# Selective scan: part of the input products as matmuls with diagonal matrices, and another spread of the table rebuilding

**Trace summary.** The page is one execution under the profiler, slowest core; times in us unless marked ns, Lnnn a source line. Parts: engine busy times, 40 slices in busy tenths (PEclk is TensorE's granted clock), DMA queues, the critical chain, the costliest instruction groups (busy, mean ns, idle before and its releaser), DMA issues. The chain is left out here.

```text
span 2397.2 us, 36580 instructions
## 1 busy us (share of the span) xinstructions
PE 1997.1 (83%) x12491; PEld 1505.2 (63%) x12491; DVE 1421.8 (59%) x3331; ACT 1146.3 (48%) x3024; POOL 827.5 (35%) x692
## 2 busy tenths in 40 slices
PE   6899999999998699777775688767699999978992
PEld 5688878878876477322225465445478878756771
DVE  3344444444446562999996655444399998974135
ACT  3555655655666542755643301133166666662221
POOL 4533343343230142467660100010355555544202
PEclk9899999999999899698998788876899999988996
DMA  2100010010000410000001500004300000014385
GB/s 93 44 19 27 22 41 27 18 45 27 19 18 1 155 40 14 1 0 1 0 1 36 193 3 2 3 25 178 104 1 1 1 1 2 1 42 185 129 252 173
DMA packets 38699, 116.57 MB, mean 49 GB/s; under 512 B 5698, under 2 KB 6722, under 8 KB 34034
## 3 DMA queue, kind: packets, MB, share of 16 engines
q1 hardware_dynamic: 35956, 105.84, 12.8%
q0 software_dynamic: 2560, 8.39, 1.1%
HBM read 90.62 MB, written 23.59 MB: 48 GB/s over the span
## 5 line engine op out<-in xcount | busy, mean ns | idle before, releaser
L746 DVE TENSOR_TENSOR gqa_out_t_lo<-bank,gqa_out_t_hi 128x256 fp32r<-128x256 f32 x128 | 54.3, 425 | 306.4 <-ACT gqa_out_t_hi L648 306.4
L1262 PE MATMUL bank<-ssm_read_out,ident 128*128 128x512 f32 x256 | 157.4, 708 | 64.6 <-POOL ssm_read_out L1360 53.8
L1360 POOL TENSOR_TENSOR ssm_read_out<-ssm_state,ssm_c_row 128x512 f32<-128x512 f32 x128 | 167.1, 1306 | 96.0 <-DVE ssm_state L1461 92.3
L634 ACT ACTIVATE gqa_scores<-gqa_scores,gqa_denominators 128x128 f32<-128x128 f32 (+1 forms) x256 | 102.7, 448 | 145.9 <-DVE gqa_denominators L738 145.9
L264 PE MATMUL bank<-ident,branch 128*128 128x128 f32 x256 | 56.1, 401 | 126.5 <-ACT branch L239 126.2
L1461 DVE TENSOR_TENSOR_SCAN ssm_state<-ssm_decay,bank 128x512 f32<-128x512 f32 x128 | 155.4, 1214 | 2.2 <-ACT ssm_decay L1344 1.6
L405 POOL TENSOR_TENSOR gqa_q_sq<-gqa_q_t 128x512 f32<-128x512 f32 x64 | 66.5, 1040 | 249.4 <-ACT gqa_q_t L603 246.7
L2358 POOL TENSOR_TENSOR mla_queries_t<-mla_queries_t,mla_rotated 64x256 f32<-64x256 f32 x128 | 92.6, 724 | 167.2 <-DVE mla_rotated L2403 167.2
L1262 PEld LDWEIGHTS bank<-ssm_read_out,ident 128*128 128x128 f32 x256 | 45.7, 211 | 140.6 <-POOL ssm_read_out L1360 116.1
L264 PEld LDWEIGHTS bank<-ident,branch 128*128 128x128 f32 x256 | 48.0, 212 | 135.0 <-ACT branch L239 124.2
L2272 PE MATMUL bank<-mla_w_value_out,mla_out_t 128*128 128x512 f32 x256 | 130.8, 594 | 0.0
(11 more groups left out here) (429 smaller groups left out, 6407.7 us busy)
## 6 DMA issues: line engine op xcount, KB each, us to landing
gqa_weights<-in_Wqkv SPq DMA_DIRECT2D x8, 1536.0 KB, 6.7
gqa_weights<-in_Wo SPq DMA_DIRECT2D x8, 1024.0 KB, 4.8
moe_experts<-in_w SPq DMA_DIRECT2D x16, 512.0 KB, 10.9
moe_by_slot<-mix_zero SPq DMA_DIRECT2D x31, 256.0 KB, 7.7
moe_tile_rows<-moe_by_slot SPq DMA_DIRECT2D x31, 256.0 KB, 3.7
moe_tile_down<-in_down SPq DMA_DIRECT2D x31, 256.0 KB, 3.2
moe_results<-moe_tile_out SPq DMA_DIRECT2D x31, 256.0 KB, 3.5
mla_w_out<-in_w_out SPq DMA_DIRECT2D x4, 1024.0 KB, 6.4
```

What stands on the lines that cost most here:

```text
L634: ins = nc.scalar.activation(p, p, ACT.Copy, scale=den[:, u % 3, i:i + 1])
L1262: nc.tensor.matmul(bank[Y + i][:], ident[:], hc[:, u % READS, :], start=(n == 0), stop=(n == STATES - 1)).then_inc(S["y_mm"], 1)
L1360: nc.gpsimd.tensor_tensor(hc[:, u % READS, :], hs[:, u % SCANS, :], c_row[:, (u // 2) % CS, :], ALU.mult).then_inc(S["read"], 1)
```

**Old kernel.**

- time, median of 3: 2400.26 us (2399.46 to 2406.18)
- profiled execution: its own time, its span: 2399.01 us, 2397.2 us
- busy over the span: TensorE matmul, VectorE, ScalarE, GpSimd: 83%, 59%, 48%, 35%
- stage of the scan, 960 to 1240 us: VectorE busy: 257.4 of 280 us
- scan instructions (L1461), all: 155.4 us, 1214 ns each
- reads by GpSimd (L1360), all: 167.1 us, 1306 ns each
- additions over states by TensorE (L1262), all: 157.4 us

**Task.**

```python
# third block: x is (4, 256, 512)
A = -jnp.exp(A_log)                                  # (512, 16)
xp = jnp.einsum('bld,rd->blr', x, x_proj_w)
dt_in, B, C = xp[..., :16], xp[..., 16:32], xp[..., 32:]
dt = jax.nn.softplus(jnp.einsum('blr,dr->bld', dt_in, dt_proj_w) + dt_proj_b)
dA = jnp.exp(dt[..., None] * A)
dBx = dt[..., None] * B[:, :, None, :] * x[..., None]
def step(h, inp):
    dA_t, dBx_t, C_t = inp
    h = dA_t * h + dBx_t
    return h, jnp.einsum('bdn,bn->bd', h, C_t)
_, ys = jax.lax.scan(step, h0, ...)                  # over the 256 tokens
y = jnp.moveaxis(ys, 0, 1) + D * x
# second block: (x @ gate.T) * (x @ up.T) @ down.T with int8 weights and a scale per row
```

**Change tried.** In pairs 2 and 3 the drive of every even unit (chunk 0 of the pair) comes from TensorE: the transposed dt*x (four blocks of 128 tokens) is the stationary operand and a diagonal matrix with the block's B values the moving one, four matmuls per unit. The diagonals for all 16 states are written by ScalarE during pairs 0 and 1; B is copied and transposed at the start. The transposition of dt*x goes through PSUM and ScalarE once per pair. The additions over states are issued one unit later in TensorE's order. The two logarithms of the softplus follow each other directly, and the slots of dt and dt*x on VectorE are moved. In the feed-forward, turns 1 to 9 of the table rebuilding keep two picks each, the tenth block gets none, and the eleventh gets the remaining ten (before: two per block, and the last six after the eleventh).

```diff
@@ -850,7 +850,6 @@
...
                            [branch[:, t, :] for t in range(NT // 2, NT)], sb("lut_arm", [P, C])[:])
-        TURNS = -(-table.TOTAL // 2)
         block = ctx.enter_context(nc.Block())
...
@@ -934,11 +933,10 @@
...
                     act.wait_ge(S["u_cast"], KC)
-                if n < IC:
+                if n < table.LAST - 1:
                     table.leaves(act, n + 1)
                 if n == IC - 1:
-                    for turn in range(IC + 1, TURNS + 1):
-                        table.leaves(act, turn)
+                    table.leaves(act, table.LAST)
...
@@ -959,11 +957,10 @@
...
                     table.find_bits(dve)
-                if n < IC:
+                if n < table.LAST - 1:
                     table.picks(dve, n + 1)
                 if n == IC - 1:
-                    for turn in range(IC + 1, TURNS + 1):
-                        table.picks(dve, turn)
+                    table.picks(dve, table.LAST)
                 if n == NH2 * IC - 1:
...
@@ -984,6 +981,7 @@
...
     TOTAL = KC * len(PICKS)
+    LAST = 10
     LAST_READ = {j: n + 1 for n, (_, j, _) in enumerate(PICKS)}
...
@@ -1026,11 +1024,13 @@
...
     def picks_by(self, turn):
-        return max(0, min(self.TOTAL, 2 * turn))
+        return max(0, min(self.TOTAL, 2 * turn) if turn < self.LAST else self.TOTAL)
...
-        done, ahead = self.picks_by(turn), self.picks_by(turn + 1)
+        if turn >= self.LAST:
+            return KC * self.LEAVES
+        done, ahead = self.picks_by(turn), min(self.TOTAL, 2 * turn + 2)
         o, n = divmod(max(0, ahead - 1), self.PER)
...
@@ -1150,9 +1150,9 @@
...
               13: ("minus", 0), 14: ("exp", 1), 15: ("out", 0), 16: ("plus", 1), 17: ("minus", 1), 18: ("out", 1),
-              19: ("ln", 0), 20: ("ln", 1)}
+              20: ("ln", 0)}
     POOL_AT = {11: ("fix", 0), 13: ("fixed", 0), 17: ("fix", 1), 19: ("fixed", 1)}
-    DVE_AT = {22: ("dt", 0), 24: ("dt", 1), 28: ("dtx", 0), 30: ("dtx", 1)}
+    DVE_AT = {22: ("dt", 0), 23: ("dtx", 0), 25: ("dt", 1), 29: ("dtx", 1)}
     with ExitStack() as ctx:
...
@@ -1160,7 +1160,10 @@
...
         x_t = sb("x_t", [P, KC, TOKENS])
-        xp_dt = sb("xp_dt", [RANK, TOKENS])
+        xp_dt = sb("xp_dt_and_b", [RANK + STATES, TOKENS])
+        b_t = sb("b_t", [P, HALF // P, RANK + STATES])
+        diag = sb("b_diagonal", [P, STATES, HALF // P, P])
+        dtx_t = sb("dt_x_t", [P, 2, HALF // P, P])
         xp = sb("xp_hi_and_lo", [ROWS, TOKENS], FP32R)
...
@@ -1174,7 +1177,7 @@
...
             "minus", "ln", "fix", "fixed", "dt", "dtx", "x_t_dve", "x_t_pool", "around", "b_mm", "c_mm", "c_row", "decay",
-            "drive", "scan", "read", "y_mm", "y", "y_tr", "y_copied")}
+            "drive", "scan", "read", "y_mm", "y", "y_tr", "y_copied", "b_tr", "b_t", "diag", "dtx_tr", "dtx_t", "pe_drive")}
         block = ctx.enter_context(nc.Block())
...
@@ -1182,6 +1185,16 @@
...
             return 2 * (q % 2) + i
+        DTX_T_AT = 28
+        FIRST_BY_PE = UNITS // 2
+        def drives(u):
+            return u + 1 if u < FIRST_BY_PE else FIRST_BY_PE + (u - FIRST_BY_PE + 1) // 2
+        def by_block(ap):
+            return ap.rearrange("p (b m) -> p b m", m=P)
...
@@ -1208,14 +1221,42 @@
...
                 nc.tensor.matmul(bank[into][:], dtw[:, chunk(q, i) * P:(chunk(q, i) + 1) * P],
-                                 xp_dt[:, tok(half)], start=True, stop=True).then_inc(S["z_mm"], 1)
+                                 xp_dt[0:RANK, tok(half)], start=True, stop=True).then_inc(S["z_mm"], 1)
+            def turn_b():
+                pe.wait_ge(S["xp_dt"], 2)
+                for b in range(HALF // P):
+                    at = HALF + b * P
+                    ins = nc.tensor.transpose(bank[DRIVE][:, b * 32:(b + 1) * 32], xp_dt[:, at:at + P],
+                                              ident[0:32, 0:32])
+                ins.then_inc(S["b_tr"], 1)
+            def turn_dtx(q):
+                pe.wait_ge(S["dtx"], 2 * q + 1)
+                pe.wait_ge(S["y_copied"], 2 * (q - 1))
+                for b in range(HALF // P):
+                    ins = nc.tensor.transpose(bank[Z][:, b * P:(b + 1) * P], dtx[:, q % 2, 0, b * P:(b + 1) * P], ident[:])
+                ins.then_inc(S["dtx_tr"], 1)
+            def drive(v):
+                q, r = divmod(v, PER_PAIR)
+                n = r // 2
+                pe.wait_ge(S["dtx_t"], q - 1)
+                pe.wait_ge(S["diag"], n + 1)
+                pe.wait_ge(S["scan"], v - 1)
+                for b in range(HALF // P):
+                    ins = nc.tensor.matmul(bank[DRIVE][:, b * P:(b + 1) * P], dtx_t[:, q % 2, b, :],
+                                           diag[:, n, b, :], start=True, stop=True)
+                ins.then_inc(S["pe_drive"], 1)
...
                 else:
-                    pe.wait_ge(S["drive"], 2 * (j - 1))
+                    pe.wait_ge(S["drive"], drives(2 * j - 3))
                 nc.tensor.matmul(bank[B + j % 2][:], sel[:, n:n + 1].broadcast_to([ROWS, P]), xp[:, tok(half)], start=True,
...
@@ -1223,6 +1264,8 @@
...
                     pe.wait_ge(S["c_row"], j)
+                if j == 1:
+                    pe.wait_ge(S["xp_lo"], 2)
                 nc.tensor.matmul(bank[CB][:], sel[:, STATES + n:STATES + n + 1].broadcast_to([ROWS, P]), xp[:, tok(half)], start=True,
...
@@ -1243,12 +1286,27 @@
...
             rows_in(1)
+            turn_b()
             pe.wait_ge(E["sel_r"], 1)
...
             rows(1)
+            def add_up(u):
+                q, r = divmod(u, PER_PAIR)
+                n, i = divmod(r, 2)
+                if q and n == 0:
+                    pe.wait_ge(S["y"], 2 * (q - 1) + i + 1)
+                pe.wait_ge(S["read"], u + 1)
+                nc.tensor.matmul(bank[Y + i][:], ident[:], hc[:, u % READS, :], start=(n == 0),
+                                 stop=(n == STATES - 1)).then_inc(S["y_mm"], 1)
             for u in range(UNITS):
                 q, r = divmod(u, PER_PAIR)
-                n, i = divmod(r, 2)
+                i = r % 2
+                if r == DTX_T_AT and 2 <= q + 1 < PAIRS:
+                    turn_dtx(q + 1)
+                if i == 0 and FIRST_BY_PE <= u + 2 < UNITS:
+                    drive(u + 2)
                 if i == 0 and u // 2 + 2 < UNITS // 2:
...
@@ -1256,11 +1314,9 @@
...
                     out(q - 1, half_pair)
-                if q and n == 0:
-                    pe.wait_ge(S["y"], 2 * (q - 1) + i + 1)
-                pe.wait_ge(S["read"], u + 1)
-                nc.tensor.matmul(bank[Y + i][:], ident[:], hc[:, u % READS, :], start=(n == 0),
-                                 stop=(n == STATES - 1)).then_inc(S["y_mm"], 1)
+                if u:
+                    add_up(u - 1)
+            add_up(UNITS - 1)
             for i in range(2):
...
@@ -1271,7 +1327,8 @@
...
                 act.wait_ge(S["xp_mm"], half + 1)
-                nc.scalar.activation(xp_dt[:, tok(half)], bank[B + half][0:RANK, :], ACT.Copy).then_inc(S["xp_dt"], 1)
+                nc.scalar.activation(xp_dt[:, tok(half)], bank[B + half][0:RANK + STATES, :],
+                                     ACT.Copy).then_inc(S["xp_dt"], 1)
                 nc.scalar.activation(xp[:, tok(half)], bank[B + half][0:ROWS, :], ACT.Copy).then_inc(S["xp_hi"], 1)
...
@@ -1315,6 +1372,16 @@
...
+            def spread_b(n):
+                for b in range(HALF // P):
+                    ins = nc.scalar.activation(diag[:, n, b, :], ident[:], ACT.Copy,
+                                               scale=b_t[:, b, RANK + n:RANK + n + 1])
+                ins.then_inc(S["diag"], 1)
+            def copy_dtx(q):
+                act.wait_ge(S["dtx_tr"], q - 1)
+                nc.scalar.activation(dtx_t[:, q % 2], by_block(bank[Z][:]), ACT.Copy).then_inc(S["dtx_t"], 1)
             take_rows(0)
...
@@ -1323,26 +1390,36 @@
...
             take_rows(1)
+            act.wait_ge(S["b_tr"], 1)
+            nc.scalar.activation(b_t[:], bank[DRIVE][:, 0:P].rearrange("p (b m) -> p b m", m=32),
+                                 ACT.Copy).then_inc(S["b_t"], 1)
             act.wait_ge(S["zeroed"], 1)
             act.wait_ge(S["a"], 1)
+            act.wait_ge(S["b_t"], 1)
             take_c(0)
...
                     take_c(u // 2)
+                if r == DTX_T_AT + 1 and 2 <= q + 1 < PAIRS:
+                    copy_dtx(q + 1)
                 kind, half_pair = ACT_AT.get(r, (None, None))
...
                     soften(kind, q + 1, half_pair)
+                    if kind == "ln":
+                        soften("ln", q + 1, 1)
                 if n == 0:
...
                                      ACT.Exp, scale=a_neg[:, chunk(q, i), n:n + 1]).then_inc(S["decay"], 1)
+                if i and q < 2 and n % 2:
+                    spread_b(STATES // 2 * q + n // 2)
             for i in range(2):
...
@@ -1422,7 +1499,7 @@
...
                 if q >= 2:
-                    dve.wait_ge(S["drive"], PER_PAIR * (q - 1))
```

(12 more changed lines are left out.)

**Forecast.** The prediction took VectorE to set the pace in the scan. Its terms, 22 us gained less 5, 4 and 1 us, summed to 12 us, so 2388 us, range 2377 to 2400 us.

**After the run.** Faster: a run takes 0.81% less time than it did.

| | before | after |
|---|---|---|
| median | 2399.94 us (2399.46 to 2406.18, 6 runs) | 2381.5 us (2377.51 to 2389.6, 6 runs) |
| ratio of the two, 95% interval | | 0.9919 (0.9907 to 0.9931) |
| profiled execution: time, span | 2399.01, 2397.2 us | 2377.51, 2375.7 us |
| first to last start of a scan instruction | 262.6 us | 238.2 us |
| ... first half of the tokens (64 units) | 132.3 us | 126.9 us |

The change is faster by 0.81%, about 19 us. Blocks are measured from the first VectorE instruction of one layer norm to that of the next. The scan's block with the norm ahead of it became 24.6 us shorter, and the blocks that are not listed differ by 0.7 us or less each. The profiled execution of the kernel after was its fastest of six, so the two spans differ by 21.5 us, more than the medians do.

What follows compares the result with a forecast made beforehand.

Steps and rivals of the forecast that it cites:

- 22 us from the products: Scan, last 64 units: a pair takes 3.15 us on VectorE, 0.69 us less, over 32 pairs 22 us gained.
- TensorE's work fitted: Scan, last 64 units: TensorE needs 2.7 us of a pair's 3.15 us, which fits at the high clock.
- 5 us for TensorE's low clock: Scan, last 64 units: in stretches at 1.2 GHz TensorE takes over 5 us a pair; 5 us taken off.
- 4 us for ScalarE, part of it for the diagonals: Scan: ScalarE limits some second-half units and writes 64 diagonal blocks in the first half; 4 us off in all.
- the 1 us for a later start of the scan: Start of the scan: it begins later, which costs about 1 us more.
- the forecast's 12 us: Whole kernel: the gain left from 22 us after taking off 5, 4 and 1 us.
- Table rebuilding, nothing: Feed-forward: two picks move between blocks where TensorE has long matmuls ahead; no effect, within 1 us.

**Why the prediction came out right, and what in it was wrong.**

The forecast was 2388 us, faster, with 2377 to 2400 us as its range; 2381.5 us was measured. The direction and the main mechanism were right: VectorE set the pace, and products taken from it shortened the scan. One of the forecast's losses did not occur and another was too large, and it missed one gain and one loss.

**The main cause.** The scan, from its first to its last scan instruction, fell from 262.6 to 238.2 us by two causes of the change together. VectorE, which sets the pace, was freed of 32 products: with all products left on VectorE and the rest of the change kept, the scan took 255.3 us, so they are worth 17.1 us in it. TensorE's new order, with each addition over states issued one unit later, is the other: with the old order and the rest of the change kept, the scan took 249.2 us, so it is worth 11.0 us. Alone, in the kernel before, the order gave 7.5 us (255.1 us), and all but the order gave 13.4 us; together they gave 24.4 us. The scan's length repeats: a second profile with the scan of the kernel before had 262.1 us, two more with that of the kernel after 238.2 and 238.8 us. In the whole program each of the two causes is worth about 0.43 to 0.44% on top of the other.

**22 us from the products: right in its arithmetic.** The forecast took 32 pairs of units at 3.15 instead of 3.84 us. The steady pair took 3.07 us. In the last group of 32 units, which has no softplus beside it, the products gave 60.2 - 49.0 = 11.2 us of the 12.3 us that 16 pairs would give. In the third group, which has it, they gave only 67.36 - 62.32 = 5.04 us (both against the change without the products): over these two groups VectorE waited 2.9 us for the diagonal matmuls, 2.5 us for the decays, and 1.6 us for nothing that the profile shows. TensorE's work fitted, as forecast, but barely: from 1190 to 1230 us it is recorded as busy for all 40 us, at a granted clock of 1.00.

**5 us for TensorE's low clock: wrong.** The step that failed was to carry the clock of the kernel before (0.86 from 1150 to 1186 us) over to an engine with more work. In the same stretch with the products the granted clock was 1.00. Two things raised it. Over the second half of the tokens it was 0.89 before, 0.95 with the new order alone (0.93 in the whole change without the products), 0.99 with the products in the old order, and 1.00 with both.

**4 us for ScalarE, part of it for the diagonals: too much.** The 64 diagonal blocks took 390 ns each and kept ScalarE busy for 20.3 us in the first half, yet the first 32 units took 63.1 us with and without them. Of the term, 2.5 us of waits for decays in the second half were left. The low clock and ScalarE together, 9 us in the forecast, stand against 7.0 us of waits that VectorE did have, so their sum was near by luck: the reasons were others. Of the 1 us for a later start of the scan, 0.3 us was seen, less than profiles of kernels with the old start differ by (37.4 to 38.1 us after the start of the block).

**Missed: TensorE's order.** The forecast read the additions as work and not as a place in a queue. With the old order put back, which is the change as the forecast had priced it, the rest gave 13.4 us in the scan and about 9 us in the whole, near the forecast's 12 us. In the kernel before, the row broadcast that VectorE needs stood behind additions that wait for other engines, and VectorE waited 5.4 us for it in five places, up to 2.3 us at a time. One place in the trace was enough to see it: TensorE stood still for 3.49 us before the first addition of a new pair, then ran at the low clock (2.08 instead of 1.12 us for an addition), and only after two more groups of matmuls came the broadcast.

**Table rebuilding, nothing: right.** The whole change took 2382.6 us (0.9915 of the time before) with the old spread and 2381.5 us (0.9919) with the new.

**Missed: about 5 us given back.** 24.4 us less in the scan became about 19 us less in the whole. The totals of the kernels without the products follow the scan: with all products left on VectorE the whole gained 0.37% or 8.9 us and the scan 7.3 us, with the order alone 0.26% or 6.2 us and 7.5 us. With the products in the old order the whole gained 4 us less than the scan (0.38% or 9.1 us, and 13.4 us). A part of the loss is in the head mixer, a later block with the same code in all kernels: 246.2 to 249.6 us in three kernels with the products and 241.4 to 245.2 us in three without. TensorE waits there for its instructions, up to 2.8 us at a time: in all 110 such waits the matmuls go on 1.2 to 1.6 us after a packet of the instruction queue landed. These waits sum to 25.6 to 28.5 us in the three kernels without the products, 28.9 to 30.9 us in the three with them, and 29.9 us in the kernel before with 268 idle matmuls in front, whose mixer took 246.8 us. So more instructions ahead of the mixer may be what lengthens it, but with one profile of each kernel that is not shown, and how they would do it stays open. Without the loss the time would have been near 2399.9 - 24.4 = 2375.5 us by an estimate, just below the range: the range held because what was missed goes opposite ways.

**What to carry to other kernels.**

Where one engine sets the pace, look in the in-order queue of each engine that feeds it: a piece that it needs soon should not stand behind one that waits for a third engine. Moving that piece ahead was worth two thirds here of what it gave to take a quarter of the pacing engine's products away, and the two together gave more than the sum of each alone. The clock of the trace before is no price for work that is added to an engine: here TensorE's rose from 0.89 to 0.95 by another order of the same work and to 0.99 by more work.

**What the runs showed of the hardware that was not expected.**

- TensorE's granted clock over the second half of the tokens was 0.89 before, 0.95 with another order of the same work, 0.99 with the diagonal matmuls in the old order and 1.00 with both.
- Matmuls of 128 columns in float32 started 0.1 us apart (eight in 0.81 us, at a clock of 1.00).
- Two scans of 128x512 directly behind each other took 2.33 us, less than twice the 1.21 us of one.
- In the head mixer, 2048 matmuls of 32x32 by 16 columns, TensorE waited 25.6 to 30.9 us for instructions: each of the 110 waits over 0.9 us in eight traces ended 1.2 to 1.6 us after a 16384-byte packet of the instruction queue landed.
